# Two-part features and single-pass float32r sums in the first gather of a graph network kernel

## Chip, cores and metric

The kernel runs on 1 core of one Trainium2 chip. The metric is the device time of one execution in microseconds; lower is better.

## What is computed

Four graph layers follow one another over 6,250 nodes of 256 features and 106,250 edges sorted by destination. The change touches the first, where each node sums the features of its neighbours:

```python
agg = jax.ops.segment_sum(h[src], dst, num_segments=N)   # h: (6250, 256) float32, 106,250 edges
z = (1.0 + eps_gin) * h + agg
t = jnp.dot(z, W1) + b1
t = jax.nn.relu(_batchnorm(t, g1, bt1))
...
x = _layernorm(x + _L0_gnn_ref(x, edge_index, ...), axis=-1)
```

## The kernel before

The kernel is a sequence of stages with an all-engine barrier between them. `step_tables` makes the tables of steps (which chunk of 128 edges goes with which block of 128 nodes) and loads the features into SBUF. `first_gather` then fetches, for each of 832 chunks, 128 feature rows of 1 KB by an indirect DMA that GpSimd issues, into a ring of 16 slots; in each of 880 steps TensorE multiplies a 128x128 one-hot matrix (made by VectorE, four steps at a time) with a slot and adds to a PSUM bank, in float32. A column of ones beside the features counts the edges of a node. GpSimd goes on, four chunks at a time, once the SyncE queue has relayed that the slots were landed and summed. Beside these steps the same stage counts and ranks the edges for a later stage (`bin_positions`), with small products on TensorE and comparisons on VectorE, and SyncE writes 520 KB of fill values after each eighth chunk. ScalarE takes a finished bank and clears it.

Of the kernel before, what the change touches and what calls it, by code (L numbers as in the profile page):

```python
# [4 lines left out]

F32 = mybir.dt.float32
BF16 = mybir.dt.bfloat16
I32 = mybir.dt.int32
ALU = mybir.AluOpType
ACT = mybir.ActivationFunctionType  # L10
# [2 lines left out]
P = 128  # L13
# [5 lines left out]
NW = -(-N // P)  # L19
NPAD = NW * P  # L20
# [14 lines left out]
PAD_DST = 1 << 20  # L35
BIG = 1e30
LOW = -1e37
PLACES = 4
BANKS = 4
BANK = 512  # L40
# [31 lines left out]
class Arena:  # L72
# [5 lines left out]
    def take(self, shape, dt=F32):  # L78
        words = int(np.prod(shape[1:])) * (2 if dt == BF16 else 4)
        words = -(-words // 4)  # L80
        part = self.region[0:shape[0], self.at:self.at + words]
        self.at += words
        assert self.at <= self.region.shape[1], (self.at, self.region.shape)
        if dt != F32:
            part = part.bitcast(dt)
        if len(shape) == 3:
            part = part.rearrange("p (a b) -> p a b", a=shape[1])
        if len(shape) == 4:
            part = part.rearrange("p (a b c) -> p a b c", a=shape[1], b=shape[2])
        return part  # L90


def psum(nc, ctx, name, shape, dt=F32):
    return ctx.enter_context(nc.psum_tensor(name, shape, dt))


def sems(nc, k, *names):

    new = [nc.alloc_semaphore(n) for n in names]
    k.stage_sems += new  # L100
    return new
# [96 lines left out]
def step_tables(nc, k, dst_rows, src_rows, x_rows):  # L198
# [4 lines left out]
    with ExitStack() as ctx:  # L203
# [19 lines left out]
        key_f = room.take([P, RT, P])  # L223
        low_key = room.take([1, 1])
        place = room.take([P, RT, P], BF16)
        last_ps = psum(nc, ctx, "last_ps", [NW - 1, 2, 512])
        wrow_ps = psum(nc, ctx, "wrow_ps", [1, 2, 512])
        wcol_ps = psum(nc, ctx, "wcol_ps", [P, RT])
        ends_ps = psum(nc, ctx, "ends_ps", [1, NW - 1])
        turn_ps = [psum(nc, ctx, f"turn_ps{i}", [P, P]) for i in range(2)]  # L230
        (s_last, s_x, s_const, s_ident, s_lastf, s_lastb, s_count, s_ended, s_wps, s_chunk, s_gat, s_rel, s_rows,
         s_turn, s_tab, s_dve, s_place, s_lasts) = sems(
            nc, k, "t_last", "t_x", "t_const", "t_ident", "t_lastf", "t_lastb", "t_count", "t_ended", "t_wps",
            "t_chunk", "t_gat", "t_rel", "t_rows", "t_turn", "t_tab", "t_dve", "t_place", "t_lasts")
        HB, HR = NC // 2, ROWS // 2
        block = ctx.enter_context(nc.Block())

        @block.sync
        def _(sp):

            sp.dma_start(last_i[:, :], dst_rows[:, P - 1:P].rearrange("c o -> o c"),
                         allow_slow_non_contiguous=True).then_inc(s_last, 16)
            sp.dma_start(k.X, x_rows.rearrange("(w p) d -> p w d", p=P)).then_inc(s_x, 16)

            sp.dma_start(k.src_p, k.src_rows).then_inc(s_x, 16)
            sp.dma_start(k.by_chunk, k.src_cols).then_inc(s_x, 16)
            sp.wait_ge(s_lasts, 4)
            sp.dma_start(k.last_row, k.lasts).then_inc(s_x, 16)
            sp.wait_ge(s_rel, 3 * RT)
            sp.dma_start(k.key_row[P:].rearrange("(t p e) -> p t e", p=P, e=P), key_f[:, :, :]).then_inc(s_rows, 16)  # L250
            sp.dma_start(k.key_row[P - 1:P].rearrange("(a b) -> a b", a=1), low_key[:, :]).then_inc(s_rows, 16)
            sp.dma_start(k.place_row.rearrange("(t p e) -> p t e", p=P, e=P), place).then_inc(s_rows, 16)
            sp.wait_ge(s_rows, 48)
            sp.wait_ge(s_x, 64)

        @block.gpsimd
        def _(pool):
# [56 lines left out]

        @block.vector
        def _(dve):
            dve.wait_ge(s_last, 16)
            dve.tensor_copy(last_f[:, :], last_i[:, :]).then_inc(s_lastf, 1)
            dve.wait_ge(s_lastb, 2)
# [20 lines left out]
            for h in range(2):  # L340
                half = slice(h * HB, (h + 1) * HB)
                dve.scalar_tensor_tensor(out=k.lasts[:, half], in0=step_no[0:1, half], scalar=float(NW + 1),
                                         in1=last_ps[0:1, h, 0:HB], op0=ALU.add, op1=ALU.subtract).then_inc(s_lasts, 1)
            dve.wait_ge(s_gat, 32 * RT)
            for t in range(RT):
                dve.tensor_scalar(dst_f[:, t, :], dst_i[:, t, :], base_col[:, t:t + 1], None,
                                  ALU.subtract).then_inc(s_rel, 1)
                dve.tensor_copy(src_f[:, t, :], src_i[:, t, :]).then_inc(s_rel, 1)
                dve.wait_ge(s_rel, 3 * t + 1)
                dve.tensor_scalar(key_f[:, t, :], dst_f[:, t, :], -0.5, P - 0.5, ALU.max, ALU.min).then_inc(s_dve, 1)  # L350
                dve.wait_ge(s_dve, 8 + t)
                dve.tensor_copy(place[:, t, :], key_f[:, t, :]).then_inc(s_place, 1)
                dve.wait_ge(s_place, t + 1)
                dve.tensor_scalar(key_f[:, t, :], key_f[:, t, :], base_col[:, t:t + 1], KEY,
                                  ALU.add, ALU.mult).then_inc(s_rel, 1)
            for t in range(RT):
                dve.wait_ge(s_turn, 2 * t + 1)
                dve.tensor_copy(k.dst[:, t * P:(t + 1) * P], turn_ps[0][:, :]).then_inc(s_tab, 1)
                dve.wait_ge(s_turn, 2 * t + 2)
                upto = min((t + 1) * P, STEPS)  # L360
                dve.tensor_copy(k.idx[:, t * P:upto], turn_ps[1][:, 0:upto - t * P]).then_inc(s_tab, 1)
# [3 lines left out]
def bin_positions(nc, k, ctx, room):  # L365
# [2 lines left out]
    above = room.take([P, P], BF16)  # L368
    ones = room.take([P, 2], BF16)
    taken = room.take([P, OCT, NW])  # L370
    fill = room.take([P, OCT, ER])
    places = room.take([P, NC])
    wide = room.take([NW, 2, OCT, NW])
    room = k.binning
    bin_i = room.take([P, NC], I32)
# [176 lines left out]

def first_gather(nc, k, table):

    width = D + 1
    with ExitStack() as ctx:
        room = Arena(k.side)
        room.take([P, NC], I32)
        ring = room.take([P, U, D + 1])
        flat = ring.rearrange("p u d -> p (u d)")  # L560
        onehot = room.take([P, HALF, P])
        zeros = room.take([1, BANK])
        sums = psum(nc, ctx, "l0_sums", [P, BANKS * BANK])
        s_zero, s_hot, s_sum, s_taken, s_free, s_here, s_used = sems(nc, k, *(f"l0_{n}" for n in (
# [6 lines left out]
        @block.gpsimd  # L571
        def _(pool):
            for c in range(NC):
                u = c % U
                if u % QUAD == 0 and c >= U:

                    pool.wait_ge(s_used, c + QUAD - U)
                pool.indirect_dma_start(ring[:, u, 0:D], None, table, bass.IndirectOffsetOnAxis(  # L578
                    ap=k.by_chunk[:, c:c + 1], axis=0)).then_inc(s_row[u], 16)

        @block.sync
# [16 lines left out]
        @block.tensor  # L598
        def _(pe):
            beside = work.tensor(pe)  # L600
            pe.wait_ge(s_zero, 2)
            clear_banks(pe, k, sums, zeros, s_sum, s_free)
            for s in range(STEPS):
                u = s % U
                if u == 0:
                    node = load_steps(nc, pe, k.win, s // U)

                chunk_ready(pe, s, node[u], s_here)
                if s % QUAD == 0:
                    pe.wait_ge(s_hot, s + QUAD)  # L610
                pe.wait_ge(s_free, node[u] & NODE_BITS)
                pe.matmul(sums[:, bank_of(node[u], width)], onehot[:, u % HALF, :],  # L612
                          flat[:, bass.ds(slot_of(s, node[u], D + 1), width)],
                          start=False, stop=True, skip_group_check=True).then_inc(s_sum, 1)
                beside(s)

        @block.vector
        def _(dve):
            def hot(s):

                if s >= HALF:
                    dve.wait_ge(s_sum, s + QUAD - HALF + 1)
                compare(dve, k, onehot[:, s % HALF:s % HALF + QUAD, :], None, k.dst[:, s:s + QUAD]).then_inc(s_hot, QUAD)

            dve.memset(ring[:, :, D:D + 1], 1.0).then_inc(s_zero, 1)
            dve.memset(zeros[:, :], 0.0).then_inc(s_zero, 1)
            hot(0)
            beside = work.vector(dve)
            for s in range(STEPS):
                if s % QUAD == 0 and s + QUAD < STEPS:  # L630
                    hot(s + QUAD)
                beside(s)
            dve.wait_ge(s_used, NC - BEHIND)
            work.finish(dve)
# [1785 lines left out]
def build(nc, k, a):  # L2420
    with ExitStack() as ctx:
# [4 lines left out]
        k.place_row = dram("place_row", [ROWS * P], BF16).ap()  # L2426
        k.kv_rows = dram("kv_rows", [NPAD, 2 * D]).ap()
        k.x3_rows = dram("x3_rows", [NPAD, D]).ap()
        k.node_gates = dram("node_gates", [NPAD, D]).ap()
        k.gate_rows = dram("gate_rows", [NPAD, 4 * D]).ap()  # L2430
        k.v_edge = dram("v_edge", [STEPS * P, D]).ap()
# [2 lines left out]
        k.edge_rows, k.src_rows, k.src_cols = a["edges"], a["src_p"], a["src_c"]  # L2434
        k.xs = sbuf(nc, ctx, "xs", [P, NW, D])
        k.X = k.xs[:, :, :]
        k.big = sbuf(nc, ctx, "big", [P, NW * AW + NW * D])
        k.acc = k.big[:, 0:NW * AW]
        k.side = k.big[:, NW * AW:NW * AW + NW * D]
        k.sims = sbuf(nc, ctx, "sims", [P, STEPS * HEADS])[:, :]  # L2440
# [36 lines left out]
        k.s_spread = [nc.alloc_semaphore(f"s_spread{n}") for n in range(2)]  # L2477
        step_tables(nc, k, a["dst"], a["src"], a["x"])
        end_stage(nc, k)
        first_gather(nc, k, a["x"])  # L2480
        end_stage(nc, k)
        gin_mlp(nc, k, a)
        end_stage(nc, k)
# [67 lines left out]
```

## Time and profile before

| | |
|---|---|
| time, median of 3 runs | 6590.19 us (6589.9 to 6593.78) |
| span of the profiled execution, on its own | 7499.8 us |
| PE / DVE / ACT / POOL busy in the span | 71% / 42% / 8% / 64% |
| first gather issue of the gather stage | 58.51 us from the start |
| last product of the gather stage starts | 1375.7 us from the start |
| PE clock in slices 1 to 7 of 40 | 8776766 tenths |
| DMA in slices 1 to 7 of 40 | 4444433 tenths busy, 124 to 136 GB/s |

The span of the profiled execution is 14% longer than the timed median, so a length read from the profile is not the same length in the timed run. PE is TensorE's matmuls, PEld its weight loads, DVE VectorE, ACT ScalarE, POOL GpSimd, SP SyncE; a name with a q is an engine's instruction queue. The page cuts the span in 40 slices of 187.5 us. Counts of matmuls are by records: the 880 float32 products of the stage have 1760.

### The profile page before, as it was taken

To read this page: it belongs to the slowest core of one execution; us is meant where nothing else is said; L and a number is where in the kernel's file an instruction comes from. 1 tells how busy PE (TensorE), PEld (TensorE's weight loads), DVE (VectorE), ACT (ScalarE), POOL (GpSimd) and SP (SyncE) were. 2 spreads that over 40 slices of the span, in tenths; PEclk is the share of its full clock that TensorE was granted. 3 is DMA by queue.
4 is the path that set the end of the run, shared out by engine and by line. 5 is a ranking of instruction groups with operands and counts; after the bars stand their busy time and mean duration, and the time that the engine had idled before them with its cause. 6 is when DMAs were issued, how large, how long until landed. Compare 5 with 4: busy or idle time off the path is not lost. (4 is left out here: it accounts for less than half of the span.)

```text
span 7499.8 us, 81478 instructions
## 1 busy us (share of the span) xinstructions
PE 5346.5 (71%) x17709; PEld 3051.3 (41%) x17709; DVE 3152.0 (42%) x6909; ACT 577.2 (8%) x1543; POOL 4784.2 (64%) x4827
## 2 busy tenths in 40 slices
PE   5666777668556565536566688788888888888887
PEld 2333333454222222224444477333333344444443
DVE  2122444458555555584444588311111123333317
ACT  0000000243000000010000002200000000000004
POOL 5666656667566666676777534666666666666665
PEclk8776766889776667667777799765555588888869
DMA  4444433433788888846666676333332333333346
GB/s 136 129 134 128 126 116 124 130 97 112 239 257 253 255 253 254 258 133 195 212 214 213 208 211 180 119 91 88 87 87 87 88 117 119 118 118 118 117 101 192
DMA packets 693302, 1164.31 MB, mean 155 GB/s; under 512 B 104143, under 2 KB 490427, under 8 KB 692756
## 3 DMA queue, kind: packets, MB, share of 16 engines
q0 software_dynamic: 224288, 633.55, 28.9%
q1 hardware_dynamic: 468486, 525.34, 21.8%
q8 instruction: 216, 3.54, 0.2%
q14 instruction: 202, 1.65, 0.1%
q10 hardware_dynamic: 110, 0.23, 0.0%
HBM read 870.96 MB, written 287.77 MB: 155 GB/s over the span
## 5 line engine op out<-in xcount | busy, mean ns | idle before, releaser
L2215 PE MATMUL l_sums<-big 128*128 (+1 forms) x3520 | 1692.0, 574 | 389.1 <-DVE big L195 148.4
L195 DVE TENSOR_TENSOR big<-iota_row,dst_tab 128x512 f32<-128x512 f32 x660 | 458.8, 695 | 2294.8 <-PE l_sums L2215 691.6
L1281 POOL DMA_INDIRECT bin_rows<-staging,place_tab x832 | 980.3, 1178 | 380.7 <-issue 249.2
L1167 POOL DMA_INDIRECT big<-kv_rows,idx_tab x880 | 834.3, 948 | 536.0 <-issue 245.1
L578 POOL DMA_INDIRECT big<-in_x,big x832 | 826.8, 994 | 499.9 <-SPq L148 247.5
L2172 POOL DMA_INDIRECT big<-x_rows,place_tab x880 | 887.1, 1008 | 398.0 <-issue 241.6
L2172 POOL DMA_INDIRECT big<-x_rows,idx_tab x832 | 820.4, 986 | 439.4 <-issue 242.8
L1221 PE MATMUL es_q<-big 128*128 x1760 | 723.2, 539 | 477.8 <-issue 388.8
L2215 PEld LDWEIGHTS l_sums<-big 128*128 128x128 f32 x3520 | 762.4, 258 | 544.1 <-issue 515.1
L612 PE MATMUL l_sums<-big 128*128 x1760 | 724.1, 545 | 335.4 <-issue 244.3
L1505 PE MATMUL ws_sums<-big 128*128 128x264 f32 x1760 | 555.2, 478 | 338.6 <-DVE big L1525 172.1
L1221 PEld LDWEIGHTS es_q<-big 128*128 128x128 f32 x1760 | 380.5, 252 | 777.6 <-issue 746.3
L612 PEld LDWEIGHTS l_sums<-big 128*128 128x128 f32 x1760 | 399.5, 257 | 627.8 <-issue 587.2
L1240 DVE TENSOR_TENSOR big<-es_q,big 128x256 f32<-128x256 f32 x880 | 367.4, 423 | 581.3 <-remote 299.2
L1505 PEld LDWEIGHTS ws_sums<-big 128*128 128x128 f32 x1760 | 398.7, 236 | 496.2 <-issue 416.0
L178 PEld LDWEIGHTS l_spare<-ones 128*1 128x1 bf16 x1760 | 139.1, 79 | 899.1 <-issue 899.1
L1245 DVE TENSOR_REDUCE sims<-big 128x8 f32<-128x256 f32 x880 | 355.8, 410 | 0.0
L195 DVE TENSOR_TENSOR big<-iota_row,bin_tab 128x512 f32<-128x512 f32 x220 | 151.5, 690 | 423.1 <-PE l_sums L2215 215.6
L1525 DVE TENSOR_TENSOR big<-big,sims 128x1024 f32<-128x1024 f32 x220 | 268.8, 1222 | 118.5 <-DMA big<-v_edge 114.1
L178 PE MATMUL l_spare<-ones 128*1 128x1 bf16 x1760 | 288.7, 164 | 2.7 <-issue 2.7
L1733 PE MATMUL as_sums<-sims 128*128 128x129 f32 x1760 | 247.0, 289 | 38.0 <-issue 18.9
L2128 PE MATMUL gp_g<-sims,big 128*128 128x512 f32 x392 | 238.8, 693 | 32.4 <-DVE big L2088 32.4
(298 smaller groups left out, 5205.5 us busy)
## 6 DMA issues: line engine op xcount, KB each, us to landing
v_edge<-big SPq DMA_DIRECT2D x880, 128.0 KB
big<-v_edge SPq DMA_DIRECT2D x220, 512.0 KB
bin_rows<-big SPq DMA_DIRECT2D x110, 520.0 KB
sims<-bin_rows SPq DMA_DIRECT2D x110, 520.0 KB
staging<-in_edges SPq DMA_DIRECT2D x104, 520.0 KB
gate_rows<-big SPq DMA_DIRECT2D x49, 512.0 KB
big<-gate_rows SPq DMA_DIRECT2D x49, 512.0 KB
big<-kv_rows,idx_tab POOLq DMA_INDIRECT x880
```

Of the source, the lines that this page charges most:

```text
L178: pe.matmul(spare, ones[:, 0:1], ones[:, 0:1], start=True, stop=True)
L195: return dve.tensor_tensor(out, rows, columns.unsqueeze(2).to_broadcast([P, QUAD, P]), ALU.is_equal)
L578: pool.indirect_dma_start(ring[:, u, 0:D], None, table, bass.IndirectOffsetOnAxis(ap=k.by_chunk[:, c:c + 1], axis=0)).then_inc(s_row[u], 16)
L612: pe.matmul(sums[:, bank_of(node[u], width)], onehot[:, u % HALF, :], flat[:, bass.ds(slot_of(s, node[u], D + 1), width)], start=False, st ...
L1167: pool.indirect_dma_start(ring[:, u, :], None, k.kv_rows, bass.IndirectOffsetOnAxis(ap=k.idx[:, s:s + 1], axis=0)).then_inc(s_row[u], 16)
L1221: pe.matmul(qps[u % 4][:, 0:D], onehot[:, u % HALF, :], query[:, bass.ds(block_at[u] * D, D)], start=True, stop=True).then_inc(s_q, 1)
L1240: dve.tensor_tensor(prod[:, u % 2, :], qps[u % 4][:, 0:D], ring[:, u, 0:D], ALU.mult).then_inc(s_prod, 1)
L1245: dve.tensor_reduce(k.sims[:, at:at + HEADS], prod[:, u % 2, :].rearrange("p (h d) -> p h d", h=HEADS), AX.X, ALU.add).then_inc(s_sim, 1)
L1281: pool.indirect_dma_start(k.bin_rows, bass.IndirectOffsetOnAxis(ap=k.place[:, c:c + 1], axis=0), k.staging[:, g % 2, j, :], None).then_inc ...
L1505: pe.matmul(sums[:, bank_of(node[s % U], AW)], onehot[:, s % HALF, :], weighted[:, s % HALF, :], start=False, stop=True, skip_group_check= ...
L2172: pool.indirect_dma_start(ring[:, u, :], None, k.x3_rows, bass.IndirectOffsetOnAxis(ap=column, axis=0)).then_inc(s_row[u], 16)
L2215: pe.matmul(sums[:, bank_of(node[u] + turn, D)], onehot[:, u % HALF, :], flat[:, bass.ds(at, D)], start=False, stop=True, skip_group_check ...
```

## The change

While the tables are made, VectorE splits the features in seven groups of seven windows: the upper part is the word with its lower 12 bits cleared, the lower part is the difference. ScalarE's queue writes both parts side by side to a new table in DRAM, 2 KB a node, from two buffers; the load of the features is cut in seven. The first gather then reads rows of 2 KB from that table, and each step multiplies the one-hot matrix, now float32r as the rows are, with each of the two parts in two products that add to the same bank. The ones column becomes two columns wide, copied in. Two small tiles of `bin_positions` move to another buffer to make room.

```diff
--- before.py
+++ after.py
@@ -5,6 +5,7 @@
 
 F32 = mybir.dt.float32
 BF16 = mybir.dt.bfloat16
+F32R = mybir.dt.float32r
 I32 = mybir.dt.int32
 ALU = mybir.AluOpType
 ACT = mybir.ActivationFunctionType
@@ -35,6 +36,8 @@
 PAD_DST = 1 << 20
 BIG = 1e30
 LOW = -1e37
+HIGH_BITS = -4096
+SPLIT = 7
 PLACES = 4
 BANKS = 4
 BANK = 512
@@ -88,6 +91,12 @@
         if len(shape) == 4:
             part = part.rearrange("p (a b c) -> p a b c", a=shape[1], b=shape[2])
         return part
+
+
+def one_pass(nc, k, name, part):
+
+    at = k.big_at + 4 * (part.offset - k.big[:, :].offset)
+    return nc.alloc_sbuf_tensor_at(name, [P, part.shape[1]], F32R, offset=at)[:, :]
 
 
 def psum(nc, ctx, name, shape, dt=F32):
@@ -223,15 +232,20 @@
         key_f = room.take([P, RT, P])
         low_key = room.take([1, 1])
         place = room.take([P, RT, P], BF16)
+        assert room.at <= NW * AW
+        room = Arena(k.side[:, NC:])
+        pair = room.take([P, 2, SPLIT * 2 * D]).rearrange("p n (w h d) -> p n w h d", w=SPLIT, h=2)
         last_ps = psum(nc, ctx, "last_ps", [NW - 1, 2, 512])
         wrow_ps = psum(nc, ctx, "wrow_ps", [1, 2, 512])
         wcol_ps = psum(nc, ctx, "wcol_ps", [P, RT])
         ends_ps = psum(nc, ctx, "ends_ps", [1, NW - 1])
         turn_ps = [psum(nc, ctx, f"turn_ps{i}", [P, P]) for i in range(2)]
         (s_last, s_x, s_const, s_ident, s_lastf, s_lastb, s_count, s_ended, s_wps, s_chunk, s_gat, s_rel, s_rows,
-         s_turn, s_tab, s_dve, s_place, s_lasts) = sems(
+         s_turn, s_tab, s_dve, s_place, s_lasts, s_high, s_low) = sems(
             nc, k, "t_last", "t_x", "t_const", "t_ident", "t_lastf", "t_lastb", "t_count", "t_ended", "t_wps",
-            "t_chunk", "t_gat", "t_rel", "t_rows", "t_turn", "t_tab", "t_dve", "t_place", "t_lasts")
+            "t_chunk", "t_gat", "t_rel", "t_rows", "t_turn", "t_tab", "t_dve", "t_place", "t_lasts", "t_high", "t_low")
+        s_xs = sems(nc, k, *(f"t_xs{g}" for g in range(SPLIT)))
+        s_pair = sems(nc, k, "t_pair0", "t_pair1")
         HB, HR = NC // 2, ROWS // 2
         block = ctx.enter_context(nc.Block())
 
@@ -240,7 +254,9 @@
 
             sp.dma_start(last_i[:, :], dst_rows[:, P - 1:P].rearrange("c o -> o c"),
                          allow_slow_non_contiguous=True).then_inc(s_last, 16)
-            sp.dma_start(k.X, x_rows.rearrange("(w p) d -> p w d", p=P)).then_inc(s_x, 16)
+            for g in range(SPLIT):
+                sp.dma_start(k.X[:, g * SPLIT:(g + 1) * SPLIT, :], x_rows[g * SPLIT * P:(g + 1) * SPLIT * P, :].rearrange(
+                    "(w p) d -> p w d", p=P)).then_inc(s_xs[g], 16)
 
             sp.dma_start(k.src_p, k.src_rows).then_inc(s_x, 16)
             sp.dma_start(k.by_chunk, k.src_cols).then_inc(s_x, 16)
@@ -251,7 +267,17 @@
             sp.dma_start(k.key_row[P - 1:P].rearrange("(a b) -> a b", a=1), low_key[:, :]).then_inc(s_rows, 16)
             sp.dma_start(k.place_row.rearrange("(t p e) -> p t e", p=P, e=P), place).then_inc(s_rows, 16)
             sp.wait_ge(s_rows, 48)
-            sp.wait_ge(s_x, 64)
+            sp.wait_ge(s_x, 48)
+
+        @block.scalar
+        def _(act):
+
+            for g in range(SPLIT):
+                act.wait_ge(s_low, g + 1)
+                act.dma_start(k.x_pairs[g * SPLIT * P:(g + 1) * SPLIT * P, :].rearrange("(w p) d -> p w d", p=P),
+                              pair[:, g % 2, :, :, :].rearrange("p w h d -> p w (h d)")).then_inc(s_pair[g % 2], 16)
+            act.wait_ge(s_pair[0], 16 * (SPLIT + 1) // 2)
+            act.wait_ge(s_pair[1], 16 * (SPLIT // 2))
 
         @block.gpsimd
         def _(pool):
@@ -314,6 +340,17 @@
 
         @block.vector
         def _(dve):
+            def split(g):
+
+                here = k.X[:, g * SPLIT:(g + 1) * SPLIT, :]
+                dve.wait_ge(s_xs[g], 16)
+                if g >= 2:
+                    dve.wait_ge(s_pair[g % 2], 16 * (g // 2))
+                dve.tensor_scalar(pair[:, g % 2, :, 0, :].bitcast(I32), here.bitcast(I32), HIGH_BITS, None,
+                                  ALU.bitwise_and).then_inc(s_high, 1)
+                dve.wait_ge(s_high, g + 1)
+                dve.tensor_tensor(pair[:, g % 2, :, 1, :], here, pair[:, g % 2, :, 0, :], ALU.subtract).then_inc(s_low, 1)
+
             dve.wait_ge(s_last, 16)
             dve.tensor_copy(last_f[:, :], last_i[:, :]).then_inc(s_lastf, 1)
             dve.wait_ge(s_lastb, 2)
@@ -341,6 +378,8 @@
                 half = slice(h * HB, (h + 1) * HB)
                 dve.scalar_tensor_tensor(out=k.lasts[:, half], in0=step_no[0:1, half], scalar=float(NW + 1),
                                          in1=last_ps[0:1, h, 0:HB], op0=ALU.add, op1=ALU.subtract).then_inc(s_lasts, 1)
+            for g in range(SPLIT - 2):
+                split(g)
             dve.wait_ge(s_gat, 32 * RT)
             for t in range(RT):
                 dve.tensor_scalar(dst_f[:, t, :], dst_i[:, t, :], base_col[:, t:t + 1], None,
@@ -353,6 +392,8 @@
                 dve.wait_ge(s_place, t + 1)
                 dve.tensor_scalar(key_f[:, t, :], key_f[:, t, :], base_col[:, t:t + 1], KEY,
                                   ALU.add, ALU.mult).then_inc(s_rel, 1)
+            for g in range(SPLIT - 2, SPLIT):
+                split(g)
             for t in range(RT):
                 dve.wait_ge(s_turn, 2 * t + 1)
                 dve.tensor_copy(k.dst[:, t * P:(t + 1) * P], turn_ps[0][:, :]).then_inc(s_tab, 1)
@@ -368,8 +409,9 @@
     above = room.take([P, P], BF16)
     ones = room.take([P, 2], BF16)
     taken = room.take([P, OCT, NW])
-    fill = room.take([P, OCT, ER])
-    places = room.take([P, NC])
+    early_room = Arena(k.staging.rearrange("p n r d -> p (n r d)"))
+    fill = early_room.take([P, OCT, ER])
+    places = early_room.take([P, NC])
     wide = room.take([NW, 2, OCT, NW])
     room = k.binning
     bin_i = room.take([P, NC], I32)
@@ -552,13 +594,14 @@
 
 def first_gather(nc, k, table):
 
-    width = D + 1
+    width = D + 2
     with ExitStack() as ctx:
         room = Arena(k.side)
         room.take([P, NC], I32)
-        ring = room.take([P, U, D + 1])
-        flat = ring.rearrange("p u d -> p (u d)")
-        onehot = room.take([P, HALF, P])
+        pitch = 2 * D + 2
+        flat = one_pass(nc, k, "l0_pairs", room.take([P, U * pitch]))
+        ring = flat.rearrange("p (u d) -> p u d", u=U)
+        onehot = one_pass(nc, k, "l0_onehot", room.take([P, HALF * P])).rearrange("p (u e) -> p u e", u=HALF)
         zeros = room.take([1, BANK])
         sums = psum(nc, ctx, "l0_sums", [P, BANKS * BANK])
         s_zero, s_hot, s_sum, s_taken, s_free, s_here, s_used = sems(nc, k, *(f"l0_{n}" for n in (
@@ -575,7 +618,7 @@
                 if u % QUAD == 0 and c >= U:
 
                     pool.wait_ge(s_used, c + QUAD - U)
-                pool.indirect_dma_start(ring[:, u, 0:D], None, table, bass.IndirectOffsetOnAxis(
+                pool.indirect_dma_start(ring[:, u, 0:2 * D].bitcast(F32), None, table, bass.IndirectOffsetOnAxis(
                     ap=k.by_chunk[:, c:c + 1], axis=0)).then_inc(s_row[u], 16)
 
         @block.sync
@@ -609,8 +652,10 @@
                 if s % QUAD == 0:
                     pe.wait_ge(s_hot, s + QUAD)
                 pe.wait_ge(s_free, node[u] & NODE_BITS)
-                pe.matmul(sums[:, bank_of(node[u], width)], onehot[:, u % HALF, :],
-                          flat[:, bass.ds(slot_of(s, node[u], D + 1), width)],
+                at = slot_of(s, node[u], pitch)
+                pe.matmul(sums[:, bank_of(node[u], D)], onehot[:, u % HALF, :], flat[:, bass.ds(at, D)],
+                          start=False, stop=True, skip_group_check=True)
+                pe.matmul(sums[:, bank_of(node[u], width)], onehot[:, u % HALF, :], flat[:, bass.ds(at + D, width)],
                           start=False, stop=True, skip_group_check=True).then_inc(s_sum, 1)
                 beside(s)
 
@@ -622,7 +667,7 @@
                     dve.wait_ge(s_sum, s + QUAD - HALF + 1)
                 compare(dve, k, onehot[:, s % HALF:s % HALF + QUAD, :], None, k.dst[:, s:s + QUAD]).then_inc(s_hot, QUAD)
 
-            dve.memset(ring[:, :, D:D + 1], 1.0).then_inc(s_zero, 1)
+            dve.tensor_copy(ring[:, :, 2 * D:], k.ones[:, 0:2 * U].rearrange("p (u o) -> p u o", u=U)).then_inc(s_zero, 1)
             dve.memset(zeros[:, :], 0.0).then_inc(s_zero, 1)
             hot(0)
             beside = work.vector(dve)
@@ -2426,6 +2471,7 @@
         k.place_row = dram("place_row", [ROWS * P], BF16).ap()
         k.kv_rows = dram("kv_rows", [NPAD, 2 * D]).ap()
         k.x3_rows = dram("x3_rows", [NPAD, D]).ap()
+        k.x_pairs = dram("x_pairs", [NPAD, 2 * D]).ap()
         k.node_gates = dram("node_gates", [NPAD, D]).ap()
         k.gate_rows = dram("gate_rows", [NPAD, 4 * D]).ap()
         k.v_edge = dram("v_edge", [STEPS * P, D]).ap()
@@ -2434,7 +2480,9 @@
         k.edge_rows, k.src_rows, k.src_cols = a["edges"], a["src_p"], a["src_c"]
         k.xs = sbuf(nc, ctx, "xs", [P, NW, D])
         k.X = k.xs[:, :, :]
+        k.big_at = -(-nc.sbuf_base // 32) * 32
         k.big = sbuf(nc, ctx, "big", [P, NW * AW + NW * D])
+        assert k.big_at + 4 * k.big.shape[1] == nc.sbuf_base
         k.acc = k.big[:, 0:NW * AW]
         k.side = k.big[:, NW * AW:NW * AW + NW * D]
         k.sims = sbuf(nc, ctx, "sims", [P, STEPS * HEADS])[:, :]
@@ -2477,7 +2525,7 @@
         k.s_spread = [nc.alloc_semaphore(f"s_spread{n}") for n in range(2)]
         step_tables(nc, k, a["dst"], a["src"], a["x"])
         end_stage(nc, k)
-        first_gather(nc, k, a["x"])
+        first_gather(nc, k, k.x_pairs)
         end_stage(nc, k)
         gin_mlp(nc, k, a)
         end_stage(nc, k)
```

## Rows read from the trace of the kernel before

**Rows 1.** The page's costliest groups: the stage's gathers and its sums.

```profile
L578 POOL DMA_INDIRECT big<-in_x,big x832 | 826.8, 994 | 499.9 <-SPq L148 247.5
L612 PE MATMUL l_sums<-big 128*128 x1760 | 724.1, 545 | 335.4 <-issue 244.3
```

**Rows 2.** Windows: start:end, us, busy (x) by engine, PEclk, DMA share, GB/s.

```profile
0.00:20.00 20.00, 9.47 (x23) 4.09 (x24) 3.50 (x5) 0.00 (x0) 3.42 (x18) 1.00 0.95 251
...
400.00:600.00 200.00, 128.54 (x562) 75.81 (x562) 42.26 (x72) 6.02 (x16) 129.03 (x132) 0.71 0.42 130
...
1000.00:1200.00 200.00, 148.91 (x347) 76.94 (x348) 84.55 (x158) 5.27 (x14) 117.28 (x119) 0.67 0.39 119
...
2100.00:2300.00 200.00, 118.42 (x288) 57.23 (x288) 113.96 (x288) 0.00 (x0) 123.13 (x131) 0.70 0.82 256
```

**Rows 3.** Timeline of the table stage: start us, us, engine, line, operation.

```profile
43.62 0.29 DVE L346 TENSOR_SCALAR big<-big 128x128 f32<-128x128 int32 x1 [18.23 <-DMA big<-in_src,big]
...
58.51 1.38 POOL L578 DMA_INDIRECT big<-in_x,big  x1 [16.41 <-POOLq L108]
```

## The prediction

> The gather stage lasts about 1318 us of the profile. GpSimd spends 827 us on 832 gathers and idles 500 us before them, 247.5 us of that until the queue relays that slots were summed; the rest is its own spacing [rows 1]. So TensorE's chain, at a granted clock near 0.7, sets the pace, and most in the later windows, where ranking runs beside the sums: 119 gathers in 200 us against 132 earlier [rows 2].
>
> The change halves what the sums stream: one pass over two parts instead of four over one. PE is busy 724 us with them [rows 1]; I expect about 400. Then GpSimd's own pace is the floor: (826.8 + 499.9 - 247.5) / 832 = 1.30 us a gather, 1079 us in all, 240 us less than now.
>
> What it adds: a gather carries 256 KB, which with 65 KB of fill in 1.30 us is about 250 GB/s. A later stage with 2 KB rows moved 256 GB/s at a DMA share of 0.82, but needed 1.53 us a gather [rows 2]. I give back 50 us for late landings and for ranking. The table stage must write 12.8 MB; at 251 GB/s [rows 2] that is 51 us, starting near 30 us. VectorE idles 18 us before 43.6 us, which hides part of the splitting, but the stage, which ended just before 58.5 us [rows 3], will end near 88 us: 30 us more.
>
> The sum in the profile is -240 + 50 + 30 = -160 us. The timed run is 12% shorter than the profiled span, so part of the wait may not exist there; I take -120 us.
>
> The strongest way to the other side: untraced, GpSimd already sets the pace, so the faster products give nothing, the 30 us of writing stay and the heavier gathers slow the stage by as little as 10 us, for 6630 us.
>
> I predict 6470 us, with a range of 6375 to 6620 us; the chances are 0.73 faster, 0.06 within 0.2%, 0.21 slower.

## The result: 0.3% slower, and what the profile after shows

| | before | after |
|---|---|---|
| time, median of 7 runs | 6589.9 us | 6610.91 us |
| lowest to highest | 6578.35 to 6594.2 | 6599.16 to 6615.23 |
| ratio after / before, 95% interval | | 1.0029 [1.0019, 1.0039] |
| span of the profiled execution | 7499.8 us | 6597.2 us |

The change costs about 21 us (the interval is 13 to 26 us); -120 us was forecast. The last row is the first thing to read: the profile after agrees with the timed runs (6597.2 against 6610.91 us; its execution is the shortest of the seven), the one of before did not. So before is profiled a second time in the first experiment below, and the profile after is best read beside that one. The ratios here and below are of fast executions alone: one of twelve of a later kernel, with one float32r product a step, took 8760 us at a mean granted clock of 0.492 and is not in its ratio.

The costliest groups that answer to [rows 1], from the page of after (out<-in, count, busy us, mean ns of one, idle us before them and what ended most of it):

```profile
L621 POOL DMA_INDIRECT l_pairs<-x_pairs,big x832 | 825.0, 992 | 283.3 <-issue 235.8
L656 PE MATMUL l_sums<-l_pairs,l_onehot 128*128 x880 | 481.8, 547 | 198.2 <-SPq L146 137.2
L658 PE MATMUL l_sums<-l_pairs,l_onehot 128*128 x880 | 367.8, 418 | 0.0
```

GpSimd now waits almost only for its own spacing ("issue"), and the wait for summed slots is gone from the top place. PE's two groups together take 849.6 us by their records, not less than the 724.1 us of the one group of before. Sums of busy time don't show the saving, because records overlap: in a backlog a product starts each 0.215 us, while its record lasts 0.41 us (the lines stand under "Why the prediction was wrong").

The windows of after that answer to [rows 2] (columns as there):

```profile
0.00:20.00 20.00, 9.34 (x23) 4.10 (x24) 3.50 (x5) 0.00 (x0) 3.41 (x18) 1.00 0.95 247
...
40.00:60.00 20.00, 0.69 (x2) 0.32 (x2) 16.56 (x41) 0.00 (x0) 5.78 (x4) 1.00 0.87 319
...
400.00:600.00 200.00, 144.56 (x656) 99.27 (x654) 47.74 (x81) 6.77 (x18) 152.79 (x156) 1.00 0.82 256
...
800.00:1000.00 200.00, 184.64 (x450) 103.72 (x450) 110.00 (x205) 6.77 (x18) 153.05 (x155) 1.00 0.82 254
```

155 gathers in 200 us is one in 1.29 us, where the prediction's floor was 1.30 us, at the DMA share of 0.82 and within 2 GB/s of the 256 GB/s that it named. The rate is the same without and with ranking beside it. That floor was reached, and the time still rose.

The table stage of after on the timeline, which answers to [rows 3]:

```profile
25.47 2.00 DVE L349 TENSOR_SCALAR big<-xs 128x1792 int32<-128x1792 int32 x1
...
27.51 2.08 DVE L352 TENSOR_TENSOR big<-xs,big 128x1792 f32<-128x1792 f32 x1
...
36.49 2.02 DVE L349 TENSOR_SCALAR big<-xs 128x1792 int32<-128x1792 int32 x1 [2.91 <-DMA x_pairs<-big]
...
51.53 0.28 DVE L385 TENSOR_SCALAR big<-big 128x128 f32<-128x128 int32 x1
...
58.91 2.01 DVE L349 TENSOR_SCALAR big<-xs 128x1792 int32<-128x1792 int32 x1
...
66.89 0.28 DVE L399 COPY dst_tab<-turn_ps 128x128 f32<-128x128 f32 x1
...
76.02 1.45 POOL L621 DMA_INDIRECT l_pairs<-x_pairs,big  x1 [29.33 <-POOLq L117]
```

VectorE reaches its first table operation 7.9 us later (51.53 for 43.62), spends 8 us more between the tables and their copies (58.91 to 66.89), and the first feature gather is issued at 76.02 instead of 58.51 us: 17.5 us. The 1.6 us that are left lie at the stage's end: from the last table copy to the first operation of the gather stage VectorE waits 2.5 us instead of 0.9, and the last store, issued at 67.0 us, lands 6.7 to 8.1 us later.

### The profile page after: what moved, and what is told of

It reads as the page before. It is cut to its first block and busy times, and to the rows that moved or that the text cites. A ratio compares the mean times of both kernels' runs of the same rounds, so it can differ in the third digit from the quotient of the medians.

```text
span 6597.2 us, 82392 instructions
## 1 busy us (share of the span) xinstructions
PE 5243.9 (79%) x17709; PEld 3078.3 (47%) x17709; DVE 3189.1 (48%) x6923; ACT 575.2 (9%) x1543; POOL 4762.5 (72%) x4827
## 5 line engine op out<-in xcount | busy, mean ns | idle before, releaser
L2260 PE MATMUL l_sums<-big 128*128 (+1 forms) x3520 | 1600.3, 546 | 174.9 <-DMA big<-x_rows,place_tab 99.7
L2217 POOL DMA_INDIRECT big<-x_rows,place_tab x880 | 863.8, 982 | 268.1 <-issue 246.7
L621 POOL DMA_INDIRECT l_pairs<-x_pairs,big x832 | 825.0, 992 | 283.3 <-issue 235.8
L1266 PE MATMUL es_q<-big 128*128 x1760 | 773.0, 573 | 176.9 <-DVE big L1285 174.4
L2260 PEld LDWEIGHTS l_sums<-big 128*128 128x128 f32 x3520 | 722.2, 244 | 333.6 <-issue 304.0
L204 DVE TENSOR_TENSOR big<-iota_row,dst_tab 128x512 f32<-128x512 f32 x440 | 305.5, 694 | 1017.5 <-PE l_sums L2260 855.3
L656 PE MATMUL l_sums<-l_pairs,l_onehot 128*128 x880 | 481.8, 547 | 198.2 <-SPq L146 137.2
L1266 PEld LDWEIGHTS es_q<-big 128*128 128x128 f32 x1760 | 403.0, 267 | 495.4 <-issue 463.6
L656 PEld LDWEIGHTS l_sums<-l_pairs,l_onehot 128*128 128x128 f32 x880 | 258.6, 294 | 457.3 <-issue 454.1
L204 DVE TENSOR_TENSOR l_onehot<-iota_row,dst_tab 128x512 fp32r<-128x512 f32 x220 | 152.9, 695 | 648.9 <-PE l_sums L658 648.9
L658 PE MATMUL l_sums<-l_pairs,l_onehot 128*128 x880 | 367.8, 418 | 0.0
L658 PEld LDWEIGHTS l_sums<-l_pairs,l_onehot 128*128 128x128 f32 x880 | 292.9, 333 | 0.0
```

The source lines that it names most:

```text
L204: return dve.tensor_tensor(out, rows, columns.unsqueeze(2).to_broadcast([P, QUAD, P]), ALU.is_equal)
L621: pool.indirect_dma_start(ring[:, u, 0:2 * D].bitcast(F32), None, table, bass.IndirectOffsetOnAxis(ap=k.by_chunk[:, c:c + 1], axis=0)).the ...
L656: pe.matmul(sums[:, bank_of(node[u], D)], onehot[:, u % HALF, :], flat[:, bass.ds(at, D)], start=False, stop=True, skip_group_check=True)
L1266: pe.matmul(qps[u % 4][:, 0:D], onehot[:, u % HALF, :], query[:, bass.ds(block_at[u] * D, D)], start=True, stop=True).then_inc(s_q, 1)
L2217: pool.indirect_dma_start(ring[:, u, :], None, k.x3_rows, bass.IndirectOffsetOnAxis(ap=column, axis=0)).then_inc(s_row[u], 16)
L2260: pe.matmul(sums[:, bank_of(node[u] + turn, D)], onehot[:, u % HALF, :], flat[:, bass.ds(at, D)], start=False, stop=True, skip_group_check ...
```

## Experiments

The theories. A: in an ordinary execution GpSimd's gathers set the pace of the gather stage, before and after, so faster sums buy nothing and the table stage's longer way is the whole result. B: the sums did set the pace, their saving is real, and something in the gather stage (2 KB rows) or the table stage ate it.

The diffs are extracts. Those of the first three kernels with an edit are shown against the changed kernel, the others against the kernel before; the split and the stores are shown by what they leave out of the changed kernel or put in its place.

### The kernel before, profiled again

No edit.

> The kernel before, unchanged, for a second profiled execution. If GpSimd sets the pace of the gather stage (theory A), the span is near 6590 us, the 832 gathers stand 1.25 to 1.32 us apart, and GpSimd waits under 40 us in all for slots that were summed. If the chain of sums sets the pace (theory B), as the first profile showed, the gathers stand 1.4 us or more apart and GpSimd waits 100 us or more for slots.

Measured: span 6591.0 us, time 6593.12 us. The gathers of features, from the answer on their line:

```profile
L578 POOL DMA_INDIRECT big<-in_x,big x832: 942/946/2463, 58.7 to 1144.4; - x167
its engine sat idle before it (us, times) until:
  issue: 244.3, 802
  POOLq L108: 16.4, 1
  SPq L148: 8.8, 29
...
DMA to landing us min/median/max: 2.7/3.3/5.6
```

and three of its windows:

```profile
400.00:600.00 200.00, 150.16 (x623) 83.17 (x622) 50.15 (x84) 6.76 (x18) 153.40 (x154) 0.74 0.49 152
...
800.00:1000.00 200.00, 168.63 (x454) 82.94 (x452) 110.54 (x206) 6.76 (x18) 153.39 (x154) 0.85 0.49 153
...
2100.00:2300.00 200.00, 152.98 (x359) 73.50 (x358) 141.85 (x358) 0.00 (x0) 151.26 (x161) 0.72 0.96 316
```

The wait for summed slots is 8.8 us, not the 247.5 us of [rows 1]; the gathers go at 154 in 200 us, as in after. Theory A holds in this execution, and the profile that the prediction rests on showed an execution that ran otherwise. From the first to the last gather issue the kernel takes 1144.4 - 58.7 = 1085.7 us here and 1154.0 - 76.0 = 1078.0 us after the change: 7.7 us, not 240. Even the 7.7 us can't be laid to the sums: two kernels below with the gather stage of before, unchanged, have 1079.8 and 1086.3 us.

What differs is how many gathers are held up. In this profile 169 of the 832 last over 1 us, 46.4 us beyond the median of 946 ns in all; in after it is 139 and 37.9 us. Of the 169, 160 begin inside a VectorE operation that reads two tensors in SBUF (the one-hot comparisons at L195, ranking at L472 and L480). None of the 47 that begin inside ranking's multiplication at L488 is held up, which has one input in SBUF and one in PSUM.

The third window is of the later stage with 2 KB rows that [rows 2] show at 131 gathers and 256 GB/s: here it has 161 gathers, one in 1.24 us, at 316 GB/s. So that row, too, was stretched.

### The table stage alone

```diff
-        first_gather(nc, k, k.x_pairs)
+        first_gather(nc, k, a["x"])      # first_gather and bin_positions as in the kernel before
```

> Only the split and the writing of the 2 KB table are added; the gather stage is the one of before and never reads the table. The first gather of the changed kernel was issued 17.5 us later than before's. Theory A: this part alone explains the result, 6590 + 17 to 22 = about 6609 us. Theory B (faster sums gained something that the heavier stages ate): the table costs 17.5 us here as well, and the difference shows in the next two runs. If the time is 6595 us or less, the loss lies in the gather stage.

Measured: 6615.78 us against 6595.22 us for before beside it, ratio 1.0029 [1.0019, 1.0039]. The 832 gathers run from 76.3 to 1162.6 us, 1086.3 us long. The split and its stores alone bring the whole loss, within the interval.

### The gather stage alone

```diff
-        first_gather(nc, k, k.x_pairs)
+        first_gather(nc, k, a["x_wide"])  # step_tables as before; x_wide: features beside zeros
```

> Only the gather stage is changed: 2 KB rows and two float32r products a step; the table comes with the inputs as features beside zeros (so the lower part is left out and the sums are a little coarser), and nothing is split or written. Theory A: nothing moves, 6580 to 6600 us. Theory B: the faster sums show, 6570 us or less. If 2 KB rows hurt more than the sums help, 6605 us or more.

Measured: 6589.08 us against 6595.22, ratio 0.9991 [0.9982, 1.0]. At best a few us are gained. One of its windows is worth a look:

```profile
400.00:600.00 200.00, 143.76 (x628) 98.43 (x628) 52.16 (x86) 6.77 (x18) 153.09 (x155) 0.50 0.82 254
```

The granted clock is 0.50 here, the 1.2 GHz level, in every window of the stage from 100 us on (0.51 in one), and 1.00, the 2.4 GHz level, in the profile of after: 155 and 156 gathers in the same 200 us. With the new sums the stage doesn't feel the clock.

### One float32r product on rows of 1 KB

```diff
-                pe.matmul(sums[:, bank_of(node[u], D)], onehot[:, u % HALF, :], flat[:, bass.ds(at, D)], ...)
-                pe.matmul(sums[:, bank_of(node[u], width)], onehot[:, u % HALF, :], flat[:, bass.ds(at + D, width)], ...)
+                pe.matmul(sums[:, bank_of(node[u], width)], onehot[:, u % HALF, :], flat[:, bass.ds(at, width)], ...)
```

> The gather stage reads rows of 1 KB as before, but makes one float32r product a step in place of the float32 one (the lower part is left out, so the sums are coarser); nothing is split or written. This is the least that the sums can cost. Theory A: no gain, 6580 to 6600 us. Theory B: a gain of 50 us or more, 6540 us or less.

Measured: 6590.78 us against 6595.22, ratio 0.9995 [0.9986, 1.0004]. The least work that the sums can be gives nothing. PE's idle time before them rises to 352.9 us, 271.4 us of it for a landed row, and the gathers stay at 157 and 152 in 200 us. This strikes theory B.

```profile
400.00:600.00 200.00, 113.16 (x462) 64.09 (x462) 52.01 (x86) 6.77 (x18) 152.28 (x157) 1.00 0.50 154
...
800.00:1000.00 200.00, 155.00 (x281) 68.88 (x281) 106.56 (x199) 6.77 (x18) 154.00 (x152) 1.00 0.48 151
```

### Rows of 2 KB with the float32 products

```diff
-                pool.indirect_dma_start(ring[:, u, 0:D], None, table, ...
+                pool.indirect_dma_start(ring[:, u, 0:2 * D], None, table, ...   # zeros beside the features
-                          flat[:, bass.ds(slot_of(s, node[u], D + 1), width)],
+                          flat[:, bass.ds(slot_of(s, node[u], 2 * D + 1) + D, width)],
```

> The kernel before with rows of 2 KB (zeros beside the features, from the inputs) and the float32 products as they were. Theory A: neither row length nor the kind of product moves the time, 6580 to 6600 us. If the faster sums of the changed kernel made up for slower landings, this one is slower by 10 us or more.

Measured: 6586.82 us against 6588.98, ratio 0.9996 [0.9986, 1.0005]. The rows land 4.1 us after their issue in the median instead of 3.3, and GpSimd waits 19.9 us for slots instead of 8.8. The time doesn't show it.

### Rows of 512 B

```diff
-                pool.indirect_dma_start(ring[:, u, 0:D], None, table, ...
+                pool.indirect_dma_start(ring[:, u, D // 2:D], None, table, ...
```

> The kernel before with gathers of 512 B a row (the first half of the features; the other half is left at zero). Theory A: the pace of GpSimd is the same whatever the rows are long, gathers 1.30 us apart, the first gather group busy near 830 us in 832 instructions, 6575 to 6600 us. If the bytes had a part in the pace, the stage would be 30 us or more shorter.

Measured: one execution, 6590.17 us beside one of 6599.15 for before; the kernel leaves out the other half of the features. Executions of one kernel lie up to 26 us apart, so such a pair of times says little, and the trace has to do. The gathers run from 58.5 to 1135.7 us, 1077.2 us, median 944 ns each. From 512 B to 2 KB a row the instruction costs GpSimd the same; the pace is that of instructions, not of bytes.

### A second product a step

```diff
+                pe.matmul(sums[:, bank_of(node[u], width)], zeros[:, 0:P], zeros[:, 0:width],
+                          start=False, stop=True, skip_group_check=True)
                 pe.matmul(sums[:, bank_of(node[u], width)], onehot[:, u % HALF, :],
```

> The kernel before with a second float32 product of the same 257 columns in every step (weights and data are zeros, so nothing is added to the sums). It shows how much slack the sums have. In the second profile of the kernel before, the gathers stood 1.30 us apart and PE was busy 77% of the first part of the stage and 84% of the part with ranking. Theory A (GpSimd sets the pace, the slack is small): the sums now set it, PE near 100%, GpSimd waits over 200 us for slots, and the stage is 300 us or more longer: 6900 to 7300 us. If the sums had a wide slack, the time would stay within 30 us of 6590.

Measured: 7793.31 us, 500 us above the upper end of what was expected. The gathers' row and a window:

```profile
L578 POOL DMA_INDIRECT big<-in_x,big x832 | 806.1, 969 | 1464.9 <-SPq L148 1257.0
```

```profile
400.00:600.00 200.00, 200.00 (x500) 91.58 (x500) 24.54 (x42) 3.75 (x10) 74.75 (x77) 1.00 0.24 77
```

This is what a stage looks like in which the sums do set the pace: PE busy in all of the window, GpSimd waiting 1257 us for slots. That direction is shown. Its size, (7793.31 - 6599.15) / 880 = 1.36 us more a step for a product that has no more columns than the first, is not explained, so the run gives no measure of the slack.

### The split without the stores, and the stores without the split

```diff
-            for g in range(SPLIT):
-                act.dma_start(k.x_pairs[...], pair[:, g % 2, ...])
```

and in the other kernel

```diff
-                split(g)
+                for h in range(2):
+                    act.dma_start(k.x_pairs[..., h * D:(h + 1) * D], k.X[:, g * SPLIT:(g + 1) * SPLIT, :])
```

> The kernel before with only VectorE's splitting of the features (14 operations of about 2.0 us), nothing written to DRAM. The first gather is issued at 58.7 us before and was issued at 76.0 us in the changed kernel. VectorE has 28 us more work, of which 18 us lie where it had nothing to do: if its chain sets the end of the stage, the first gather is issued near 69 to 71 us. If the stores set it, near 60 us.

> The kernel before with only the writing of the 2 KB table: the features themselves are stored in both halves, 12.8 MB in 14 stores, and VectorE does nothing more. The gather stage doesn't read it. If VectorE's chain sets the end of the table stage, the first gather is issued before 66 us; if the stores set it, at 70 us or later.

Measured, one execution each: with the split alone the first feature gather goes out at 73.2 us and the time is 6607.35 us; with the stores alone at 65.8 us and 6592.36 us, beside 6599.15 for before. From 58.7 us that is 14.5 and 7.1 us, where both together give 17.3 to 17.6. So the split alone makes most of the delay and the stores add some 3 us to it. The run with the stores alone doesn't price them in the changed kernel: with no split to wait for, the first store goes out at 9.3 us there and at 29.6 us in the changed kernel. For the split, 73.2 us is later than the 69 to 71 expected from its work. The timeline of the split-only kernel on GpSimd shows why:

```profile
30.56 0.94 POOL L298 DMA_INDIRECT big<-in_dst,big  x1 [0.30 <-issue]
31.81 2.44 POOL L298 DMA_INDIRECT big<-in_src,big  x1 [0.30 <-issue]
34.55 0.94 POOL L298 DMA_INDIRECT big<-in_dst,big  x1 [0.30 <-issue]
...
47.77 0.94 POOL L298 DMA_INDIRECT big<-in_src,big  x1 [0.30 <-issue]
```

and on VectorE:

```profile
29.37 2.00 DVE L339 TENSOR_SCALAR big<-xs 128x1792 int32<-128x1792 int32 x1
31.41 2.03 DVE L342 TENSOR_TENSOR big<-xs,big 128x1792 f32<-128x1792 f32 x1
33.35 2.01 DVE L339 TENSOR_SCALAR big<-xs 128x1792 int32<-128x1792 int32 x1
...
50.29 0.29 DVE L375 TENSOR_SCALAR big<-big 128x128 f32<-128x128 int32 x1 [4.89 <-DMA big<-in_src,big]
```

In the second profile of the kernel before, the last table gather stands at

```profile
41.39 0.94 POOL L282 DMA_INDIRECT big<-in_src,big  x1 [0.30 <-issue]
```

The gather at 31.81 begins inside the subtraction, whose record runs from 31.41 to 33.44, and ends at 34.25 us, 0.81 us after it: GpSimd is held until the operation with two SBUF tensors is done, then does its work. The gather at 30.56 meets only the bitwise operation and takes 0.94 us. So the last of the 14 table gathers starts at 47.77 instead of 41.39 us, and the first table operation follows at 50.29 instead of 43.84 us. The Trainium skill has this on its page "SBUF — State Buffer" (section "SBUF: two separate sides"): a VectorE operation with two SBUF inputs and a GpSimd operation that reads SBUF exclude each other for the whole instruction. The trace agrees: each of these gathers reads its row numbers from SBUF, and those begun inside a subtraction last 1.62 to 2.44 us instead of 0.94, but for one that begins 0.03 us after it.

### The first 16 gathers in the table stage

```diff
+            pool.wait_ge(s_early, 16)
+            for u in range(EARLY):            # EARLY = 12, before the table gathers
+                gather_rows(pool, k, ring, u, x_rows)
...
+            for u in range(EARLY, U):         # the other four behind them
+                gather_rows(pool, k, ring, u, x_rows)
```

> The kernel before with the first 16 gathers of feature rows issued in the table stage, 12 ahead of GpSimd's table gathers and 4 behind them; their indices need no table. The gather stage has 816 left. Theory A: the stage ends when GpSimd has issued its gathers, so 16 x 1.30 = 21 us come off, less what the table gathers are delayed by: 6572 to 6580 us. Theory B (the sums set the pace): no gain, 6590 us.

Measured: 6584.07 us against 6588.98, ratio 0.999 [0.9981, 0.9999]: a gain of some 5 us that barely clears zero, where 10 to 20 were expected. The last gather starts at 1136.6 instead of 1144.4 us. The rest of the 21 us went ahead of gather 17:

```profile
46.09 0.95 POOL L210 DMA_INDIRECT big<-in_x,big  x1 [0.30 <-issue]
72.37 1.31 POOL L210 DMA_INDIRECT big<-in_x,big  x1 [25.34 <-SPq L148]
```

With the ring full, gather 17 waits until the first sums give slots back, at 72.37 us: GpSimd idles 25.3 us there, where before it idled 16.4 us, and its work ahead of that ends 4.7 us later than the table gathers of before did (47.04 for 42.33 us).

### Comparisons with one tensor and a scalar

```diff
-    return dve.tensor_tensor(out, rows, columns.unsqueeze(2).to_broadcast([P, QUAD, P]), ALU.is_equal)
+    for j in range(QUAD):
+        ins = dve.tensor_scalar(out[:, j, :], k.iota_row[:, :], columns[:, j:j + 1], None, ALU.is_equal)
+    return ins
```

> The kernel before with each one-hot comparison of 512 columns with two SBUF tensors as inputs made by four operations of 128 columns with one tensor and one scalar a partition, in all four stages that make them. In the second profile of before a feature gather took 946 ns in the median but 1002 ns in the mean, and the long ones began inside such a comparison. If GpSimd's gathers are held up by VectorE's operations with two SBUF tensors, the mean of the first gathers falls towards 960 ns and the time by 20 to 60 us, to 6530 to 6570 us. If the long gathers have another cause, or the operations with a scalar hold GpSimd up as well, the time stays within 10 us of 6590 us or rises.

> The early gathers and the comparisons in four operations together. If each gain is its own, the early gathers take a further 5 to 8 us off the run above.

Measured: 6602.61 us against 6597.95, ratio 1.0007 [0.9999, 1.0016]; with the early gathers too 6599.39 us, 0.9999 [0.999, 1.0008]. The expectation fell. The gathers' mean went from 1002 to 990 ns only and their span from 1085.7 to 1076.2 us. The comparisons did let go of them: they had held up 84 gathers for 23.9 us beyond 946 ns, and now it is 24 and 1.7 us. But ranking, which has operations with two SBUF tensors of its own, held up 101 gathers for 33.3 us where it had been 76 and 17.8 us. What the stage gained was lost in a later one, in which GpSimd waits for VectorE: from the first to the last of its 49 gathers (L1597) it lasts 339.2 us instead of 313.4. VectorE spends 211.1 us there on 827 comparisons of 128 columns, where 206 of 512 columns took 160.5 us.

## Why the prediction was wrong

**What the time shows.** The loss of about 21 us is the longer table stage. With the split and its stores alone and the old gather stage the kernel took 6615.78 us beside 6595.22, a ratio of 1.0029 as for the whole change; with the new gather stage alone it took 6589.08 us, 0.9991 [0.9982, 1.0]. The first feature gather is issued 17.5 us later (76.0 for 58.5 us), and nothing in the gather stage pays that back, because GpSimd's gather instructions set its pace before and after: 946 ns each in the median and 0.30 us to the next, 832 times, 154 in 200 us with the old sums and 155 with the new. Ten profiles show it, of both kernels and of eight with one part changed: the 832 gathers take 1076 to 1087 us from the first issue to the last, whatever the sums or the rows are, and 1039 to 1041 us in each of the ten once the time is taken off that gathers lasted beyond 946 ns. The 3 us between 17.5 and 21 lie within the interval of the timed ratio, 13 to 26 us.

**The step that failed: that the sums set the pace of the gather stage.** It was read from GpSimd's 247.5 us of waiting for summed slots. An execution of the same kernel profiled again had a span of 6591.0 us, and this wait was 8.8 us. The profile at hand had a span of 7499.8 us beside a timed 6590 us, and the 910 us too many were spread over the waits of all stages, this one too: this stage's gathers took 1309.4 us for 1085.6, those of a later stage 1354.0 for 1098.9, while a gather itself took 949 ns for 946. The prediction saw that the span was 14% too long and took a quarter off its gain for it (160 to 120 us); it should have asked which of the waits can exist in an execution of 6590 us. GpSimd's 832 gathers at their own spacing need 1.25 x 832 = 1040 us whatever comes, and the stage that had lasted 1318 us lasts about 1100. The rival that it named, GpSimd as the pacemaker in the untraced run, is what the runs show; it got a chance of one in five and a time of 6630 us, 20 us too high.

What made the first profile long is open. It did not come back in a further profile of the same kernel, nor in the twelve of other kernels. GpSimd waited up to 7.8 us at a time for slots in it, and PE stood up to 6.6 us before a sum for no cause that the profile names (2.3 us in the second profile). Its mean granted clock was 0.742; an execution of the changed kernel in 6609 us had 0.741, so the clock alone doesn't explain it.

**Sums half as long: right, and worth nothing here.** Where PE works through a backlog at the 2.4 GHz level, the old kernel has 14 records (two a step) of float32 sums in 5.64 us, 0.81 us a step:

```profile
67.95 5.64 PE L612 MATMUL l_sums<-big 128*128 x14
```

The new one starts a product each 0.215 us, 0.43 us a step:

```profile
85.91 0.41 PE L656 MATMUL l_sums<-l_pairs,l_onehot 128*128 x1
86.12 0.42 PE L658 MATMUL l_sums<-l_pairs,l_onehot 128*128 x1
86.33 0.42 PE L656 MATMUL l_sums<-l_pairs,l_onehot 128*128 x1
```

Both lie under the 1.25 us that a gather takes. So do the old sums near the lower level: at a granted clock of 0.52 six records, three steps, took 2.93 us. With the sums cut to one float32r product a step on rows of 1 KB the kernel still took 6590.78 us (0.9995 [0.9986, 1.0004]), which is the plainest proof that the time wasn't theirs to give.

**The floor: right.** 1.30 us a gather was forecast and 1.29 measured; 250 GB/s were forecast and 253 to 256 measured at a DMA share of 0.81 to 0.82. That the DMA engines had more to give is shown too: the later stage with 2 KB rows, from which 256 GB/s and 1.53 us a gather were read, runs at 316 GB/s, a share of 0.96 and 1.24 us a gather in the second profile of the kernel before.

**Fifty us given back for late landings: wrong in size.** Rows of 2 KB with the old sums took 6586.82 us (0.9996 [0.9986, 1.0005]). They land 4.1 us after their issue instead of 3.3, and the 16-slot ring hides that: the wait for slots rises from 8.8 to 19.9 us in 1086 us.

**Thirty us for the table stage: right in kind, 17.5 measured.** The 30 us came from the stores, 12.8 MB at the 251 GB/s of the first 20 us: 51 us from 30 us on, which ends at 81 us, and nothing stands for the 7 us more to the forecast end of 88 us. The last store was issued at 67.0 us and the first gather at 76.0; from 40 to 60 us the DMA moved 319 GB/s in all. Nor did the stores make most of the delay: with the split alone the first gather was issued 14.5 us late, with both 17.3 to 17.6 us. The larger part is VectorE's 14 operations of 2.0 us, of which the prediction took part as hidden and priced none. Five of seven groups were placed in a gap of 18 us and overran it by 7.9 us, as they also waited 5.8 us for stores to free a buffer. With no stores the overrun was 6.4 us all the same: VectorE's subtractions, which read two SBUF tensors, held up the table gathers that end the gap. The other two groups stand in the chain with 8 us, and the end of the stage takes 1.6 us more.

## What to carry to other kernels

Compare the profile's span with the timed median before reading a single wait: if they differ by more than a per cent or so, take another profile or trust only what cannot be stretched, such as an instruction's own time multiplied by its count. Then ask which engine's count times spacing fills the stage (here 832 gathers at 1.25 us, 1040 of 1086 us); work taken from any other engine moves nothing, and each microsecond added to a stage in front of it is paid in full. Rows twice as long were free here, and the faster sums bought TensorE slack that the stage could not use.

## What the runs showed of the hardware

- An indirect gather of 128 rows costs GpSimd 944 to 946 ns in the median and 0.30 us to the next for rows of 512 B, 1 KB and 2 KB (spans of 832: 1077.2, 1085.7 and 1086.6 us). Four kernels with the same gather stage on rows of 1 KB span 1079.8 to 1086.3 us, so the row length makes no difference that can be told. Only the landing changes: 2.6, 2.8 to 3.3, and 4.1 to 4.2 us after the issue in the median.
- The same gather takes 2.44 us when it begins inside a VectorE subtraction of 2.03 us with two SBUF tensors, and 0.94 us inside a bitwise operation of 2.0 us with one. An operation with one input in SBUF and one in PSUM held up none of 47 gathers begun inside it. Splitting features on VectorE delayed GpSimd's table gathers by 6.4 us (47.77 for 41.39 us).
- With float32r products of 256 and 258 columns the gather stage had 155 gathers in 200 us at a granted clock of 0.50 and 156 at 1.00.
- A second float32 product a step, of zeros with one row of weights into the same PSUM bank, lengthened the kernel by about 1194 us, 1.36 us a step, where a float32 sum in a backlog takes 0.81 us. Why is open.
